# Attention kernel on one core: layer-norm gains and offsets moved into the weights that read them, and value products in another order

### What is the reference?

```python
def layernorm(x, g, b, eps=1e-05):
    mu = x.mean(-1, keepdims=True)
    var = ((x - mu) ** 2).mean(-1, keepdims=True)
    return (x - mu) / jnp.sqrt(var + eps) * g + b

def transformer_layer(bmask, query, key, values, apply_pos, p):
    k = (key @ p['kW'].T + p['kb'])            # split into heads
    q = (query @ p['kW'].T + p['kb'])
    v = (values @ p['vW'].T + p['vb'])
    att = attention(q, k, v, src_mask, dam, bmask == 0, p['gammas'])   # two softmaxes with a distance decay
    q2 = concat @ p['oW'].T + p['ob']
    x = layernorm(query + q2, p['ln1_g'], p['ln1_b'])
    if apply_pos:
        ff = jax.nn.relu(x @ p['w1'].T + p['b1']) @ p['w2'].T + p['b2']
        x = layernorm(x + ff, p['ln2_g'], p['ln2_b'])
    return x

y = transformer_layer(1, ctx, ctx, ctx, True, P(0))
x = transformer_layer(1, x, x, x, False, P(1))
x = transformer_layer(0, x, x, y, True, P(2))
```

### What does the change do?

The gain and offset of four of the five norms are no longer applied to the data. For these `scale` writes the tensor that is read later (x1T, xfT or yT), without gain and offset. The gains are multiplied into the rows of the weights that read it (kWT of layer 2, vWT of layer 2, both w1T, and three copies of the centring matrix, `centre_g`), and the offsets are taken through those weights into their bias columns by small products in the setup. The norm that makes the output keeps its affine step. Apart from that, the loops over value products run over the four column blocks outside and the two batches inside.

```diff
+        centre_g = sb("centre_g", [P, L, P])
...
-            for n in (OB, BF2):
-                last = nc.tensor.matmul(psT[:, n * L:(n + 1) * L], centre[:], cols[:, n, :], start=True, stop=True)
-            last.then_inc(wT_ready, 1)
-            pe.wait_ge(wT_done, WEIGHTS_DONE)
+            def column(k, first_one, more=()):
+                nc.tensor.matmul(psT[:, k], *first_one, start=True, stop=not more, skip_group_check=True)
+                for n, (weights, at, vector) in enumerate(more):
+                    nc.tensor.matmul(psT[:, at], weights, vector, start=False, stop=n == len(more) - 1, skip_group_check=True)
+
+            column(slice(OB * L, OB * L + L), (centre[:], cols[:, OB, :]), [(centre[:], slice(OB * L + 2, OB * L + 3), cols[:, B1, 1:2])])
+            column(slice(BF2 * L, BF2 * L + L), (centre[:], cols[:, BF2, :]),
+                   [(centre[:], slice(BF2 * L + l, BF2 * L + l + 1), cols[:, B1, l:l + 1]) for l in (0, 2)])
+            column(slice(0, L), (identf[:], cols[:, HKB, :]), [(kWT[:, 2], slice(2, 3), cols[:, B1, 1:2])])
+            column(slice(L, 2 * L), (identf[:], cols[:, VB, :]), [(vWT[:, 2], slice(L + 2, L + 3), cols[:, B2, 0:1])])
+            for n, l in enumerate((0, 2)):
+                at = 8 * L + n * FC
+                column(slice(at, at + FC), (identf[:], b1c[:, l, :]),
+                       [(w1T[:, n, k * P:(k + 1) * P], slice(at + k, at + k + 1), cols[:, B1, l:l + 1]) for k in range(FC)])
+            nc.tensor.matmul(psT[:, TOK - 1:TOK], identf[:], cols[:, HKB, 0:1], start=True, stop=True).then_inc(wT_ready, 1)
+            pe.wait_ge(wT_done, WT_DONE)
...
-                for b in range(BT):
-                    for g in range(HP):
+                for g in range(HP):
+                    for b in range(BT):
                         last = nc.tensor.matmul(psO[b * S:(b + 1) * S, g * VW:(g + 1) * VW],
...
-                        pe.wait_ge(affine_done, norm_no(i, 1, c, 1) + 1)
+                        pe.wait_ge(scaled, norm_no(i, 1, c, 1) + 1)
...
-                    nc.tensor.matmul(dst[:], centre[:], x1T[:] if layer == 2 else xT[:, layer], start=True, stop=False)
+                    nc.tensor.matmul(dst[:], centre_g[:, 1] if layer == 2 else centre[:], x1T[:] if layer == 2 else xT[:, layer],
+                                     start=True, stop=False)
...
-                    pe.wait_ge(affine_done, norm_no(i, layer, c, 1) + 1)
+                    pe.wait_ge(scaled, norm_no(i, layer, c, 1) + 1)
...
-            nc.scalar.mul(cols[:, HKB, :], cols[:, HKB, :], 0.5).then_inc(wT_done, 1)
...
             act.wait_ge(wT_ready, 4)
-            for n in (OB, BF2):
-                nc.scalar.copy(cols[:, n, :], psT[:, n * L:(n + 1) * L]).then_inc(wT_done, 1)
+            nc.scalar.mul(cols[:, HKB, :], psT[:, 0:L], 0.5).then_inc(wT_done, 1)
+            for dst, src in ((cols[:, VB, :], psT[:, L:2 * L]), (cols[:, OB, :], psT[:, OB * L:OB * L + L]),
+                             (cols[:, BF2, :], psT[:, BF2 * L:BF2 * L + L]), (b1c[:, 0, :], psT[:, 8 * L:8 * L + FC]),
+                             (b1c[:, 2, :], psT[:, 8 * L + FC:8 * L + 2 * FC])):
+                nc.scalar.copy(dst, src).then_inc(wT_done, 1)
+            for dst, src, n, l in ((kWT[:, 2], kWT[:, 2], G1, 1), (vWT[:, 2], vWT[:, 2], G2, 0), (w1T[:, 0], w1T[:, 0], G1, 0),
+                                   (w1T[:, 1], w1T[:, 1], G1, 2), (centre_g[:, 0], centre[:], G1, 0),
+                                   (centre_g[:, 1], centre[:], G1, 1), (centre_g[:, 2], centre[:], G1, 2)):
+                nc.scalar.activation(dst, src, ACT.Copy, scale=cols[:, n, l:l + 1]).then_inc(wT_done, 1)
...
-                after(dve, affine_done, n)
-                nc.vector.scalar_tensor_tensor(normed[:], centred[:], cols[:, bias, layer:layer + 1], rstd[:],
-                                               ALU.add, ALU.mult).then_inc(scaled, 1)
...
-                    dst = outT
-                    after(dve, stored, line(i, 16, 16 * c))
-                nc.vector.tensor_scalar(dst[:], normed[:], cols[:, gain, layer:layer + 1], cols[:, bias, layer:layer + 1],
+                    dst = normed
+                    after(dve, affine_done, line(i, 1, c))
+                nc.vector.scalar_tensor_tensor(dst[:], centred[:], cols[:, bias, layer:layer + 1], rstd[:],
+                                               ALU.add, ALU.mult).then_inc(scaled, 1)
...
+                if (layer, which) != (2, 2):
+                    return
+                dve.wait_ge(scaled, norm_no(i, layer, c, which) + 1)
+                after(dve, stored, line(i, 16, 16 * c))
+                nc.vector.tensor_scalar(outT[:], normed[:], cols[:, G2, 2:3], cols[:, B2, 2:3],
                                         ALU.mult, ALU.add).then_inc(affine_done, 1)
...
-WEIGHTS_DONE = 4
-WT_DONE = WEIGHTS_DONE + 2
+WEIGHTS_DONE = 3
+WT_DONE = WEIGHTS_DONE + 6 + 7
```

More of the change, by code:

```diff
@@ L368, in step @@
                         if kind == "var" and (layer, which) == (2, 2) and exists(i, c):
-                            sp.wait_ge(affine_done, norm_no(i, 2, c, 2) + 1)
+                            sp.wait_ge(affine_done, line(i, 1, c + 1))
                             sp.dma_start(out[i + c], outT[:]).then_inc(stored, 16)
@@ L459, in job @@
                     if layer == 2:
-                        pe.wait_ge(affine_done, norm_no(i, 0, c, 2) + 1)
+                        pe.wait_ge(scaled, norm_no(i, 0, c, 2) + 1)
                         src = yT
@@ L489, in job @@
                     if chunk == 0:
-                        nc.tensor.matmul(dst[:], centre[:], xfT[:], start=True, stop=False)
+                        nc.tensor.matmul(dst[:], centre_g[:, layer], xfT[:], start=True, stop=False)
                     pe.wait_ge(done["ff1"], job_count(i, "ff1", layer, c, chunk))
@@ L812, in affine, with stage @@
                 else:
-                    dst = outT
-                    after(dve, stored, line(i, 16, 16 * c))
-                nc.vector.tensor_scalar(dst[:], normed[:], cols[:, gain, layer:layer + 1], cols[:, bias, layer:layer + 1],
+                    dst = normed
+                    after(dve, affine_done, line(i, 1, c))
+                nc.vector.scalar_tensor_tensor(dst[:], centred[:], cols[:, bias, layer:layer + 1], rstd[:],
+                                               ALU.add, ALU.mult).then_inc(scaled, 1)
+            def stage(i, r, lag, *work):
+                layer, c, t = at_step(r - lag)
+                if exists(i, c):
+                    for one in work:
+                        one(i, layer, c, t)
+            def affine(i, place, layer, c, which):
+                if (layer, which) != (2, 2):
[3 more added lines that the diff above has]
+                nc.vector.tensor_scalar(outT[:], normed[:], cols[:, G2, 2:3], cols[:, B2, 2:3],
                                         ALU.mult, ALU.add).then_inc(affine_done, 1)
```

### What does the profiler show before the change?

How to read it: one execution, slowest core, us unless ns; L and a number is a source line. 1 busy time by engine, 2 the same in 40 slices (tenths; PEclk the granted TensorE clock), 3 DMA queues, 4 the chain that set the end, 5 groups by cost and what they waited for, 6 DMA issues and landing times.

```text
span 1278.5 us, 23638 instructions
## 1 busy us (share of the span) xinstructions
PE 1141.2 (89%) x6618; PEld 556.4 (44%) x6618; DVE 1140.3 (89%) x2105; ACT 1002.8 (78%) x1835; POOL 902.8 (71%) x993
## 2 busy tenths in 40 slices
PE   3777899999999999999999999999999999999866
PEld 2343444444444444444444444444444444444423
DVE  5867999999999999999999999999999999989661
ACT  1657888788888888888888889788887888888652
POOL 4847877777677777767776876867787776777360
PEclk9779999999999999999999999999999999999977
DMA  5000000000100000100010010001000001000000
GB/s 127 9 17 18 26 18 26 22 11 25 25 25 16 27 22 8 29 21 25 16 32 17 9 32 16 25 21 29 16 25 19 14 25 25 26 18 17 5 13 9
DMA packets 25112, 28.89 MB, mean 23 GB/s; under 512 B 10564, under 2 KB 12532, under 8 KB 25076
## 3 DMA queue, kind: packets, MB, share of 16 engines
q1 hardware_dynamic: 20424, 26.89, 7.8%
q10 hardware_dynamic: 4652, 1.57, 0.7%
HBM read 10.87 MB, written 4.98 MB: 12 GB/s over the span
## 4 chain that ended last, share of the span: by engine, by line
PE 38%; DVE 23%; issue 14%; ACT 10%; POOL 8%; DMA 4%; SPq 1%; DVEq 0%; POOLq 0%; ACTq 0%
PE psJ L483 8%; POOL tree L907 7%; PE psJ L492 7%; PE psS L414 5%; PE psO L440 4%; DVE W L736 4%; DVE neg L757 4%; DVE W L753 3%; DMA xT<-in_x 3%; PE psT L381 3%; DVE normed L786 2%; PE psJ L490 2%; DVE E L728 2%; ACT vx L607 2%; DVE neg L721 2%
## 5 line engine op out<-in xcount | busy, mean ns | idle before, releaser
L915 POOL TENSOR_TENSOR W<-W,decay 128x512 f32<-128x512 f32 x192 | 244.2, 1272 | 100.8 <-DVE W L736 100.8
L907 POOL TENSOR_TENSOR tree<-tree 128x128 f32<-128x128 f32 (+1 forms) x384 | 285.9, 744 | 30.1
L736 DVE TENSOR_TENSOR_SCAN W<-E,keep 128x512 f32<-128x512 f32 x192 | 283.3, 1475 | 5.2 <-ACT E L558 5.2
L907 POOL TENSOR_TENSOR tree<-E 128x256 f32<-128x256 f32 x192 | 168.6, 878 | 153.4 <-ACT E L558 152.9
L922 POOL TENSOR_TENSOR W<-W,rden 128x512 f32<-128x512 f32 x192 | 200.4, 1044 | 43.3 <-DVE rden L746 39.0
L414 PE MATMUL psS<-kx,kh 128*64 128x512 f32 x768 | 211.2, 629 | 0.0
L440 PEld LDWEIGHTS psO<-vx,PT 128*64 128x64 f32 x3072 | 157.9, 140 | 112.6 <-issue 104.9
L440 PE MATMUL psO<-vx,PT 128*64 128x34 f32 x3072 | 179.6, 229 | 4.8 <-ACT PT L587 2.4
L558 ACT ACTIVATE E<-E 128x512 f32<-128x512 f32 x192 | 120.6, 628 | 63.9 <-DVE E L728 63.5
L569 ACT ACTIVATE W<-W,small 128x512 f32<-128x512 f32 x192 | 138.3, 720 | 37.7 <-POOL W L922 36.1
L483 PE MATMUL psJ<-xfT,w1T 128*128 128x512 f32 x256 | 133.6, 616 | 28.8 <-DVE xfT L815 28.8
(11 more groups left out here) (86 smaller groups left out, 1628.5 us busy)
## 6 DMA issues: line engine op xcount, KB each, us to landing
kx<-kh SPq DMA_DIRECT2D x384, 32.0 KB, 1.9
xT<-in_ctx SPq DMA_DIRECT2D x16, 256.0 KB, 2.6
xT<-in_x SPq DMA_DIRECT2D x16, 256.0 KB, 2.6
out<-outT SPq DMA_DIRECT2D x16, 256.0 KB, 2.0
skew<-hidden ACTq DMA_DIRECT2D x1, 768.0 KB
hT<-skew ACTq DMA_DIRECT2D x2, 384.0 KB, 5.4
kx<-in_L_xattn_w SPq DMA_DIRECT2D x1, 512.0 KB, 3.8
w1T<-in_L_xattn_w SPq DMA_DIRECT2D x1, 512.0 KB, 5.5
```

The lines of the kernel that those rows point to most:

```text
L736: nc.vector.tensor_tensor_scan(W[t][:, ::-1], E[t][:, 1:H * S + 1][:, ::-1], keep[:, BMASK[layer]][:, ::-1], 0.0, ALU.add, ALU.mult).then_ ...
L907: nc.gpsimd.tensor_tensor(tree[k][:], src[:, :, 0:half], src[:, :, half:2 * half], ALU.add).then_inc(tree_step, 1)
L915: nc.gpsimd.tensor_tensor(W[t][:], W[t][:], decay[:, layer], ALU.mult).then_inc(decay_done, 1)
```

### What were the times without the change?

| | |
|---|---|
| time, median of 3 runs | 1289.16 us (1288.38 to 1293.93) |
| profiled execution, time / span | 1280.63 / 1278.5 us |
| busy PE / DVE / ACT / POOL | 1141.2 / 1140.3 / 1002.8 / 902.8 us |
| granted TensorE clock, mean of the span | 0.976 |

### Faster or slower?

The kernel now needs 1.6% less time.

The kernel after takes 1270.47 us (median of 4 runs, 1269.3 to 1272.4) against 1291.06 us before (median of 4 runs, 1288.38 to 1293.93). The ratio is 0.9842, with a 95% interval of 0.9812 to 0.9871: 1.6% faster.

The account below looks back on a forecast made before the run. VectorE and TensorE were both taken as nearly full in a 73.0 us pass, falling to 70.5 to 71 us with TensorE's 68.6 us as floor. Sum: 1289 - 33 - 1 + 10 = 1265, say 1266 us, range 1250 to 1281 us.

Parts of the forecast that it names:

- 33 us from 15 passes: Steady loop: each full pass saves about 2.2 us, over some 15 passes 33 us.
- 1 us from the last stages: Last latency-bound stages: a further saving of 1 or 2 us, counted as 1 in the sum.
- 10 us back for a longer setup: Setup: more column loads (8.7 us) and ScalarE steps (about 2 us) delay the first key product, about 10 us once.
- VectorE's 2.9 us of removed work: Loop: affine steps into xfT, yT and x1T go, 2.9 us a group, leaving VectorE about 66.5 us a pass.
- TensorE's sum as a floor: Loop: TensorE becomes the fuller engine; its 68.6 us a pass are a floor unless the value products get shorter.
- counted as nothing: Value products: alternating the batches counts as nearly nothing, since weight loads follow each other without a gap either way.
- 0.24 us for each of 40 loads: Setup: 20 column products need 40 loads at 0.24 us each, about 9.7 us, or 8.7 more than before.
- ScalarE's 13 steps: Setup: ScalarE has 13 small steps in place of 2, about 2 us more, before the first key product.
- The forecast's strongest rival: Loop: TensorE's order sets the pass, gain 0.2 us; with setup about 1296 us (slower by over 0.5%: 0.06).

### Why was the prediction right, and which of its terms were not?

The forecast of 1266 us, from 1289 us before, stands beside 1270.47 us measured against 1291.06 us, 1.6% faster. The direction and the total were right. Its terms were not: 33 us from 15 passes, 1 us from the last stages, 10 us back for a longer setup. The traces show 16.0 us from 13 passes, nothing in the last stages and 4.6 us back. Part of the errors cancelled, and the net of 24 us came near the 20.6 us of the timed runs only because these hold about 9 us more than the two traces. That the total came out so near is luck in part.

**The cause of the gain.** It comes from both halves of the change. With the folding alone the kernel took 1276.83 us, 12.1 us less than the 1288.93 us of before, with the new order of the value products alone 1280.84 us, 8.1 us less. The sum, 20.2 us, is what both together brought (20.6 us); each has an interval of several us. In a pass of the loop at full clock the folding alone gives 0.8 us, the order alone 1.1 us, and both 1.6 us (73.67 to 72.09 us).

**Folding: the mechanism held, the size did not.** The forecast gave VectorE's 2.9 us of removed work nearly in full to the pass, 2.2 us. (It took the pass for 73.0 us, the width of a fixed window; from one write of the output to the next it is 73.67 us.) Measured at full clock it is 0.8 us: 73.67 us a pass before, 72.86 us with the folding alone. The step that failed is that VectorE's sum of busy time sets the pass, down to TensorE's sum as a floor, so that each step removed counts. With the folding alone neither sum was reached: both engines were busy for 68.2 us of the 72.86. Only the steps on the chain of waits count, and these were the two that wrote xfT, which the feed-forward products on TensorE wait for. With those two alone folded the pass was 72.91 us; the other two, 1.2 us of VectorE's work, gave 0.05 us. Even the two on the chain paid 0.8 us, not their 1.4 us. In the trace TensorE's first feed-forward product had followed xfT at once. With the folding alone the chain stays on VectorE for nearly 8 us more, over two more rounds of softmax steps, and TensorE waits for the last of them. Where both engines are full, the next engine's path lies right behind the one that is shortened.

**The value products: counted as nothing, worth 1.1 us a pass at full clock.** The forecast argued that their weight loads already follow each other without a gap, and so they do: 16 loads in 0.80 us of the tile's 0.84 us. That told how fast they come in this order, not that it is a limit. With the two batches in turn, each product writes the other half of the output partitions than the one ahead of it, the instructions start in pairs, 0.007 us apart and one for each half, and a tile's 16 instructions take 0.59 us of the chain instead of 0.84. Four tiles lie on the chain in a pass, which makes 1.0 us. The busy time of the group fell from 179.6 to 129.6 us while one instruction stayed at 229 ns. The trace of before had a sign of it: the four score products of a tile, also 64 columns wide, took 1.01 us, where four products over 128 columns at 0.43 us each take 1.72 us. The Trainium skill says in "TensorEngine Tiling (Array Packing)", Key Properties, that different tiles of the array can load weights and multiply in parallel; the 50 us less of this trace agree. With the order alone the pass fell to 72.59 us. In that run's trace the dips of the clock took most of this back: over all 13 passes the mean was 73.46 us, against 73.62 us before.

**The clock, not in the forecast.** In the trace of before the 13 passes from 219.6 us on ran at a granted clock of 1.00, which is 2.4 GHz. With the new order alone, seven of 13 passes had a mean of 0.98, and a pass with such a dip took 74.3 instead of 72.6 us, 1.7 us more. The kernel after had it in three of 13 passes, which lasted 73.7 to 73.8 us instead of 72.1. In both runs the dip lies at one place of the pass, right behind the wait of TensorE for the load of x. In windows of 3 us of the run with the new order alone:

```profile
314.00:317.00 3.00, 2.92 (x9) 0.97 (x9) 2.93 (x4) 3.00 (x6) 2.70 (x4) 1.00 0.00 0
317.00:320.00 3.00, 1.38 (x21) 0.97 (x20) 2.98 (x8) 2.43 (x5) 2.69 (x4) 1.00 0.26 87
320.00:323.00 3.00, 2.96 (x5) 0.77 (x7) 2.93 (x6) 1.02 (x2) 1.63 (x3) 0.54 0.00 0
323.00:326.00 3.00, 3.00 (x21) 1.96 (x17) 2.25 (x5) 2.10 (x5) 1.43 (x2) 0.89 0.18 41
```

TensorE is busy for 1.38 of 3 us, then the clock falls to the lower of its two levels, 1.2 GHz, for 3.4 us (2 x 0.46 x 3 + 2 x 0.11 x 3). The Trainium skill describes in "TensorE: Matmul & The Clock Gate", HAM oscillation, a kernel whose waits for DMA throttle the clock again and again; by that, the dips should go with this wait. Those dips did go: with the new order and the loads of later groups left out, none lay at that place. But ten of 13 passes had a dip at another, right behind a wait of 1.28 us for the norm's output xfT, which had stood there in every pass before without one. In all the traces, every dip of these 13 passes began within 1.6 us behind a wait of TensorE of 1.28 to 1.87 us, and waits of the same lengths also stood without a dip (the wait for x before: 1.16 to 1.79 us). The dips are rare with the old order: none in the passes of before and of the folding alone, two with only the two steps into xfT folded. In these TensorE is busy for 68 to 69 us of a pass at full clock, with the new order for 65 to 66. What decides which wait is followed by a dip stays open.

**Setup: right in kind, 10 us forecast, 5.8 measured.** The forecast took 0.24 us for each of 40 loads from four loads of the kernel before. These ran at the lower clock and started 0.21 us apart, which the clock record of that trace, beginning only at 33.99 us, doesn't show; the first key product beside them took 2.07 us, where it takes 1.12 us in the loop at full clock. In the kernel after the first 30 or so of the 40 ran at full clock, 0.11 us apart, the rest at 1.2 GHz, and all took 5.5 us (15.95 to 21.50 us). ScalarE's 13 steps took 3.1 us, up to 24.68 us, where the forecast had about 2 more than before. The first key product started at 24.73 us in place of 18.89, and all of that reached the first scores: 34.60 us in place of 28.74.

**A suspicion that was wrong.** The norm that now writes x1T directly waits 0.7 us a pass for the layer 2 projection that still reads the old x1T, and this looked like a cost of the folding. With this wait taken away (the projection reads zeros) the kernel took 1271.53 us and a pass 72.13 us, the same as with it: VectorE waits for GpSimd 0.9 us a little later instead. With the step into x1T put back a pass took 72.22 us, 0.13 us more than the 72.09 us of after.

**The other side.** The forecast's strongest rival was that TensorE's order alone sets the pass, so that the folding brings 0.2 us a pass and the kernel gets slower. With the folding alone it still brought 0.8 us a pass, so that is wrong; but that TensorE was one of the bounds was right, as the value products show.

**In the trace the sum closes.** The 13 passes from the first output on took 957.09 us before and 941.12 us after, 16.0 us less; the head, up to that point, takes 224.18 instead of 219.60 us, 4.6 us more. That makes 11.4 us, and the spans differ by 11.2 us. The timed runs differ by 20.6 us, and the profiled execution of before, 1280.63 us, was faster than all others of that kernel (1284.13 us and more). No trace shows where those others lost their time.

### What carries over to other kernels?

Where two engines are busy for 94 to 95% of a loop, an instruction that is removed is worth what it does on the chain of waits, and at most as far as the next engine's path: here 2.9 us of work gave 0.8 us a pass, all of it through two of four steps. Small products that write only half of the output partitions are worth issuing with the halves in turn; it took no extra instruction here and gave more at full clock than the folding (1.1 against 0.8 us a pass). A price taken from a row of the setup holds only at the clock of that row: the same loads came every 0.21 or every 0.11 us. And compare passes of the loop, each with its granted clock, rather than spans, since a few dips of the clock hide a gain of the size sought.

### What did the runs show of the hardware that was not expected?

- Sixteen float32 instructions of 64 columns over 34 moving columns took 0.84 us with one half of the output after the other, and 0.59 us with the halves in turn, where two of different halves started 0.007 us apart.
- A kernel with less work on TensorE can lose clock in the loop: seven of 13 passes had a dip with the new order alone, none before. A dip cost 1.7 us behind the wait for x, and 1.0 us behind the wait for xfT.
- Taking away the load that TensorE waited for took away the dips behind that wait and brought others: ten of 13 passes had one behind a wait of 1.28 us for VectorE. The pass was 1.6 us shorter on average all the same.
